# Moving four stores and six transposed loads from SyncE's DMA queue to ScalarE's in an eight-core transformer layer

## The chip, the cores and the metric

The kernel runs on the 8 cores of one Trainium2 chip. Every core computes one of the eight sequences of the batch, with the same program and without talking to the others. The metric is the device time of the slowest core in microseconds (us). Each core has TensorE (matrix products), VectorE, ScalarE, GpSimd and SyncE. SyncE only issues DMAs; ScalarE computes and can issue DMAs too, each on a queue of its own. A wait or a DMA stands in an engine's instruction queue in program order: what is behind it waits with it.

## The reference

For x of shape (8, 4096, 1024), in float32:

```
n = layernorm(x)
q = relu(n Wq + bq); k = relu(n Wk + bk); v = n Wv + bv; u = n Wu + bu     (16 heads of 64)
kv = clamp of |sum over tokens of k^T v| to 0.01..100, with its sign       (per head, 64 x 64)
a = layernorm(q kv) * ln_w + ln_b
x = x + (u * a) Wo + bo
n = layernorm(x)
h = gelu(n W1^T + scale * (n's product with m1) + b1)                      (4096 wide)
x = x + h W2^T + scale * (h's product with m2) + b2
```

Here m1 and m2 are matrices made of the products of a few rows (tokens 1 to 16) of the second n; the kernel folds them into W1 and W2.

## The kernel before

A core has 4096 tokens in 8 tiles of 512 (T = 512, t = 0 to 7), 1024 columns each. All engines run programs of their own, written out by hand, and meet at semaphores. The stages in order:

**K stage.** Each tile of x is loaded (`xa`), normalised per 128 tokens (u = 0 to 3) and kept in SBUF in bf16 (`lns`, slots by `slot(t)`). TensorE needs it transposed (`ln1[t % 2]`). For tiles 0 and 1 TensorE turns it itself; for t = 2 to 7 SyncE issues a DMA transpose from SBUF to SBUF for each u (L1561). `key_chunk(t, u)` (L440) then makes the keys, 16 matmuls per u. Between tile 1 and tile 2 TensorE makes Gram matrices for two tiles (`gram`, L459), and after tile 7 those of the other six by seven products (`gram_product`, L485), from which kv follows. ScalarE's loop over c = 0 to 23 goes with the chunks from tile 2 on: chunk c is tile 2 + c // 4, u = c % 4. Each round takes, for 3 <= c < 19, `rstd1` of a later chunk (an Ln and an Exp, L778 and L781), then `relu_k` of this chunk (L798), then `norm1` of the later chunk (L789). Loads of x for tiles 4 to 7 (L794) are issued from ScalarE's queue too. The normalised tiles are also stored to DRAM (`ln1_d`), by SyncE in `store_ln1` (L1555): tile t - 2 after the transposes of tile t for t = 4 to 7, and tiles 6 and 7 after the loop. The stores of tiles t share a semaphore `d_ls[t % 2]`. They are read back, transposed, for the next stage.

**Attention stage.** For each tile q, u, the attention product and the output projection; the second layernorm (`lnb`) is stored by SyncE to `ln3_d`, the residual to `x1_d`.

**FFN.** W1 is loaded and m1 folded in by VectorE (`fold_piece`, L1301), and W2 likewise (L1347). Tile 0 is plain (`ffn1` L549, `ffn2_plain` L566). Tile 1 has a plain FFN1. All other matrix products use Strassen-like forms with seven products instead of eight: `ffn1_products` (L721) and `ffn2_products` (L617). FFN2 of a tile runs through 14 positions (`pos`) of 16 matmuls. Their weights (sums of W2 parts) lie in DRAM (`w2p_d`), but for positions 3 and 5 that stay in SBUF, and are streamed by SyncE into a ring of five buffers of 1 MB (`load_unit`, L1628): a load waits until the buffer's earlier position has been used. The input of FFN1 for tile t is the transposed load of `ln3_d[t]` into `l3c`, which has one buffer (`turn_l3`, L1612; 1 MB). VectorE's `x_sums(t + 1)` (L1443 to L1447) reads it when the fifth of the seven products of tile t's FFN2 has been added, and FFN1 of tile t + 1 needs its results. SyncE issues the load for tile t + 1 within its loop over the positions of tile t:

```
for pos in range(8 if t == 1 else 7, 14):
    load_unit(t, pos)
    if pos == 8 and 1 < t < NT - 1:
        e.wait_ge(d_xq[C11], 16 * (t + 1))
        turn_l3(t + 1)
```

`d_xq[C11]` says that the last quarter of the residual of tile t has been loaded by GpSimd. ScalarE copies FFN1's products from PSUM (`copied`, L1019) and applies gelu (`gelus`, L1030); in FFN2 it has nothing to do.

Of the kernel before, what the change touches and what calls it, by code (L numbers as in the profile page):

```python
# [13 lines left out]
NT = 8  # L14
# [13 lines left out]
C11, C12, C21, C22 = range(4)  # L28
# [53 lines left out]
def build_nc():  # L82
# [15 lines left out]
    ln1_d = nc.dram_tensor("ln1_d", [NT, T, D], BF16, kind="Internal").ap()  # L98
    x1_d = nc.dram_tensor("x1_d", [NT, T, D], F32, kind="Internal").ap()
    ln3_d = nc.dram_tensor("ln3_d", [NT, T, D], BF16, kind="Internal").ap()  # L100
# [9 lines left out]
    def at(name, cols, dt, off):  # L110
        return nc.alloc_sbuf_tensor_at(name, [128, cols], dt, offset=off)
# [6 lines left out]
    l3c = at("l3c", 4096, BF16, L3O)  # L118
# [77 lines left out]
    def sub(buf, u):  # L196

        return buf[:, u * D:(u + 1) * D]

    def rows(d):  # L200

        return d.rearrange("(u p) c -> p u c", p=128)

    def chunks(buf):
        return buf.ap().rearrange("p (k s) -> p k s", s=T)

    def subs(buf):
        return buf.ap().rearrange("p (u c) -> p u c", c=D)
# [71 lines left out]
    def slot(t):  # L280

        return t - 2 if 2 <= t < 6 else 4 + t % 2

    def ln_rows(i):
        return lns.ap().rearrange("p (s c) -> p s c", c=1024)[:, 4 * i:4 * i + 4, :]
# [37 lines left out]
    def keyed(t, u):  # L323

        return 12 + u + 1 if t == 0 else 8 + 8 * t + 2 * u + 2
# [13 lines left out]
    d_ls = [sem("d_ls%d" % i) for i in range(2)]  # L339
# [3 lines left out]
    d_l3s, d_e1, d_e2, d_l3 = [  # L343
        sem(n) for n in ("d_l3s", "d_e1", "d_e2", "d_l3")]
    d_xq = [sem("d_xq%d" % i) for i in range(4)]
# [12 lines left out]
    v_nb, a_ln = sem("v_nb"), sem("a_ln")  # L358
# [11 lines left out]
    p_h, a_h, p_y, v_yb, v_out = [sem(n) for n in ("p_h", "a_h", "p_y", "v_yb", "v_out")]  # L370
    p_m, p_f, v_y, v_hs, v_t, v_tp = [
        sem(n) for n in ("p_m", "p_f", "v_y", "v_hs", "v_t", "v_tp")]
    p_s, a_c, v_c, a_hs, v_tt, v_xs, v_t1 = [
        sem(n) for n in ("p_s", "a_c", "v_c", "a_hs", "v_tt", "v_xs", "v_t1")]
# [399 lines left out]
    def act(e):  # L774
        def rstd1(n):
            u = n % 4
            e.wait_ge(v_m1, n + 1)
            e.activation(rst[:, u:u + 1], mv[:, 2 * u + 1:2 * u + 2], AF.Ln,  # L778
                         bias=eps_c).then_inc(a_r1, 1)
            e.wait_ge(a_r1, 2 * n + 1)  # L780
            e.activation(rst[:, u:u + 1], rst[:, u:u + 1], AF.Exp, scale=-0.5).then_inc(a_r1, 1)  # L781

        def norm1(n):
            t, u = n // 4, n % 4
            e.wait_ge(v_nb, n - 7)
            if u == 0 and t >= 6:
                e.wait_ge(p_g, 8)
                e.wait_ge(d_ls[t % 2], 16)
            e.activation(sub(ln_tm[slot(t)], u), sub(xa[t % 2], u), AF.Identity,  # L789
                         bias=nbt[:, u:u + 1], scale=rst[:, u:u + 1]).then_inc(a_ln, 1)  # L790

        def load_x(t):
            e.wait_ge(a_ln, 4 * t - 12)
            e.dma_start(out=subs(xa[t % 2]), in_=rows(x_d[t])).then_inc(d_xa[t % 2], 16)  # L794

        def relu_k(t, u):
            e.wait_ge(v_k, keyed(t, u))
            e.activation(sub(k_tm[slot(t)], u), sub(k_tm[slot(t)], u), AF.Relu).then_inc(a_k, 1)  # L798
# [36 lines left out]
        turned(1, 0)  # L835
        rstd1(5)
        relu_k(0, 0)
        turned(1, 1)
        rstd1(6)
        relu_k(0, 1)  # L840
        relu_k(0, 2)
        turned(1, 2)
        rstd1(7)
# [6 lines left out]
        for i in range(8):  # L850
# [3 lines left out]
            if i % 4 == 3:  # L854
                load_x(4 + i // 4)
        for c in range(24):
            if 3 <= c < 19:
                rstd1(13 + c)
            relu_k(2 + c // 4, c % 4)
            if 3 <= c < 19:  # L860
                norm1(13 + c)
                if c in (6, 10):
                    load_x((21 + c) // 4)
# [140 lines left out]
        def copied(t, d, i):  # L1004

            n = 8 * (t - 2) + d
            if d == 0 and i == 0:
                e.wait_ge(d_out[C12], 16 * t)
            elif d == 0 and i == 2:
                e.wait_ge(d_out[C21], 16 * t)  # L1010
            elif d == 1 and i == 0:
                e.wait_ge(d_out[C22], 16 * t)
            elif d == 1 and i == 2:
                e.wait_ge(d_out[C11], 16 * t)
            elif d == 6 and i == 2:
                e.wait_ge(a_hs, 8 * (n - 1) + 2)
            e.wait_ge(p_s, 7 * n + i + 1)
            src = (bank(4 + n % 2), bank(6 + n % 2), bank(3))[i]
            e.copy(scratch(d, i), src).then_inc(a_c, 1)  # L1019

        def gelus(t, d, i, after, upper, th):

            n = 8 * (t - 2) + d
            if d == 0 and i == 0:
                e.wait_ge(p_m, 14 * (t - 1))
                e.wait_ge(v_hs, 10 * (t - 1))
            e.wait_ge(v_c, 6 * n + after)
            for q in (0, 1):
                c = 16 * upper + 2 * d + q
                e.activation(h_sb[:, c * T + 256 * th:c * T + 256 * th + 256],  # L1030
                             scratch(d, i)[:, q * 256:(q + 1) * 256], AF.Gelu,
                             bias=b1s[:, c:c + 1]).then_inc(a_hs, 1)

        for t in range(2, NT):
            for d in range(9):
                if d:
                    gelus(t, d - 1, 1, 5, 1, 1)
                if d < 8:
                    copied(t, d, 0)
                if d:  # L1040
                    gelus(t, d - 1, 3, 6, 0, 0)
                if d < 8:
                    copied(t, d, 1)
                    copied(t, d, 2)
                    gelus(t, d, 0, 1, 0, 1)
                    gelus(t, d, 2, 3, 1, 0)
# [478 lines left out]
    def sp(e):  # L1525
# [28 lines left out]
        def store_ln1(t):  # L1554
            e.dma_start(out=rows(ln1_d[t]), in_=ln_rows(slot(t))).then_inc(d_ls[t % 2], 16)  # L1555

        for t in range(2, NT):
            for u in range(4):
                e.wait_ge(a_ln, 4 * t - 7 + u)
                e.wait_ge(p_k, keyed(t - 2, u))  # L1560
                e.dma_start(out=chunks(ln1[t % 2])[:, :, u * 128:(u + 1) * 128],  # L1561
                            in_=sub(ln_tm[slot(t)], u), transpose=True
                            ).then_inc(d_tr[t % 2][u], 16)
            if t >= 4:
                store_ln1(t - 2)
        e.wait_ge(p_k, keyed(6, 3))
        e.wait_ge(d_ls[0], 16)
        e.dma_start(out=chunks(ln1[0]), in_=ln1_d[0], transpose=True).then_inc(d_l1[0], 16)
        store_ln1(6)
        store_ln1(7)  # L1570
        e.wait_ge(p_g, 12)
        e.wait_ge(d_ls[1], 16)
        e.dma_start(out=chunks(ln1[1]), in_=ln1_d[1], transpose=True).then_inc(d_l1[1], 16)
# [7 lines left out]
        for t in range(NT):  # L1581
            if t + 2 < NT:
                e.wait_ge(p_u, 8 * t + 8)
                e.dma_start(out=chunks(ln1[t % 2]), in_=ln1_d[t + 2],
                            transpose=True).then_inc(d_l1[t % 2], 16)
# [18 lines left out]
        e.wait_ge(d_x1s[1], 64)  # L1604
        e.wait_ge(d_l3s, 128)

        def turn_l3(t):
            if t < 3:
                e.wait_ge(p_h, 32 * t)
            else:  # L1610
                e.wait_ge(p_s, 56 * (t - 2))
            e.dma_start(out=chunks(l3c), in_=ln3_d[t], transpose=True).then_inc(d_l3, 16)  # L1612

        def store_unit(pos, src):
            e.dma_start(out=w2p_d[STREAMED.index(pos)], in_=src[:]).then_inc(stored(pos)[0], 16)

        def load_unit(t, pos):

            n = RINGED.index((t, pos))
            ot, op = RINGED[n - 5]  # L1620
            if op % 2:
                e.wait_ge(p_m, 14 * (ot - 1) + op + 1)
            else:
                e.wait_ge(p_f, 7 * (ot - 1) + op // 2 + 1)
            e.wait_ge(*stored(pos))
            if ot == 1 and op < 8:
                e.wait_ge(*stored(op))
            e.dma_start(out=unit(t, pos)[:], in_=w2p_d[STREAMED.index(pos)]).then_inc(d_ul[n % 5], 16)  # L1628

        turn_l3(1)  # L1630
        e.wait_ge(v_f2, 128)
        for pos in (4, 6, 7):
            store_unit(pos, unit(1, pos))
# [5 lines left out]
        store_unit(2, unit(1, 2))  # L1639
        store_unit(1, unit(1, 1))  # L1640
        for t in range(1, NT):
            if t == 1:
                turn_l3(2)
            for pos in range(8 if t == 1 else 7, 14):
                load_unit(t, pos)
                if pos == 8 and 1 < t < NT - 1:
                    e.wait_ge(d_xq[C11], 16 * (t + 1))
                    turn_l3(t + 1)
            if t + 1 < NT:
                for pos in (0, 1, 2, 4, 6):  # L1650
                    if pos == 2:
                        e.wait_ge(d_out[C11], 16 * (t + 1))
                    load_unit(t + 1, pos)
# [150 lines left out]
    with nc.Block("main") as block:  # L1804
        block.tensor(pe)
        block.vector(dve)
        block.scalar(act)
        block.sync(sp)
        block.gpsimd(pool)
# [49 lines left out]
```

## Time and profile before

| What | us |
|---|---|
| median of 3 runs | 1427.1 |
| lowest and highest run | 1422.51 and 1530.14 |
| the profiled execution's own time | 1427.01 |
| span of its slowest core (core 7) | 1425.5 |
| spans of the other cores | 1412.5 to 1421.6 |
| TensorE busy on core 7 | 1397.0 (98%) |
| VectorE busy | 1052.0 (74%) |
| ScalarE busy | 572.6 (40%) |
| DMA | 253.25 MB, 178 GB/s over the span |

The span goes from a core's first to its last instruction; the time of an execution is that of the slowest core. In the rows, PE is TensorE, PEld its weight loads, DVE VectorE, ACT ScalarE, POOL GpSimd; SPq and ACTq are the issuing of DMAs by SyncE and ScalarE. L numbers are lines of the kernel before.

### The profile page before, as it was taken

To read this page: it belongs to the slowest core of one execution; us is meant where nothing else is said; L and a number is where in the kernel's file an instruction comes from. 1 tells how busy PE (TensorE), PEld (TensorE's weight loads), DVE (VectorE), ACT (ScalarE), POOL (GpSimd) and SP (SyncE) were. 2 spreads that over 40 slices of the span, in tenths; PEclk is the share of its full clock that TensorE was granted. 3 is DMA by queue.
4 is the path that set the end of the run, shared out by engine and by line. 5 is a ranking of instruction groups with operands and counts; after the bars stand their busy time and mean duration, and the time that the engine had idled before them with its cause. 6 is when DMAs were issued, how large, how long until landed. Compare 5 with 4: busy or idle time off the path is not lost.

```text
span 1425.5 us, 23707 instructions; the slowest of 8 cores (1412.5 to 1425.5 us)
## 1 busy us (share of the span) xinstructions
PE 1397.0 (98%) x7918; PEld 769.3 (54%) x7918; DVE 1052.0 (74%) x1578; ACT 572.6 (40%) x1029; POOL 276.5 (19%) x226
## 2 busy tenths in 40 slices
PE   7998999999999999999999999999999999999998
PEld 4443444444444444444444477377485584774863
DVE  5756794286688776876963988778797787887884
ACT  3666400545754355524024046065073280460640
POOL 0534600252345434500110000000000001000000
PEclk9999999999999999999999999999999999999999
DMA  8669854736994356478887762843925818619444
GB/s 257 210 170 244 192 112 89 192 67 175 232 217 108 119 178 176 113 160 166 150 286 235 203 211 70 249 185 119 280 104 171 281 52 257 245 63 280 162 148 177
DMA packets 140293, 253.25 MB, mean 178 GB/s; under 512 B 95376, under 2 KB 95376, under 8 KB 125584
## 3 DMA queue, kind: packets, MB, share of 16 engines
q1 hardware_dynamic: 125952, 184.63, 43.8%
q0 software_dynamic: 12112, 58.73, 17.3%
q10 hardware_dynamic: 2112, 8.39, 1.9%
q8 instruction: 67, 1.10, 0.3%
q14 instruction: 50, 0.41, 0.1%
HBM read 190.91 MB, written 62.91 MB: 178 GB/s over the span
## 4 chain that ended last, share of the span: by engine, by line
PE 89%; DMA 7%; DVE 2%; issue 1%; SPq 1%; ACT 0%; DVEq 0%; POOL 0%; ACTq 0%; POOLq 0%
PE psum L617 23%; PE psum L721 21%; PE psum L397 15%; PE psum L699 7%; PE psum L549 5%; PE psum L485 5%; PE psum L440 5%; PE psum L566 4%; DMA w<-w1t 2%; PE psum L459 2%; DMA w<-w2p_d 1%; DMA w<-w2t 1%; PE psum L526 1%; PE psum L517 1%; DMA ln<-lns 1%
## 5 line engine op out<-in xcount | busy, mean ns | idle before, releaser
L617 PE MATMUL psum<-w,hs 128*128 128x512 bf16 x1120 | 243.8, 379 | 4.6 <-DMA w<-w2p_d 4.4
L1030 ACT ACTIVATE h_sb<-x_sb,cf 128x256 bf16<-128x256 f32 x384 | 174.4, 503 | 59.7 <-DVE x_sb L1489 22.9
L1019 ACT COPY x_sb<-psum 128x512 f32<-128x512 f32 x144 | 78.5, 575 | 290.6 <-PE psum L721 290.6
L617 PEld LDWEIGHTS psum<-w,hs 128*128 128x128 bf16 x1120 | 109.2, 98 | 138.2 <-issue 7.4
L1409 DVE TENSOR_TENSOR hs<-h_sb 128x2048 bf16<-128x2048 bf16 x70 | 84.3, 1221 | 61.6 <-PE psum L617 41.8
L397 PE MATMUL psum<-ln,wu_sb 128*128 128x512 bf16 x512 | 118.7, 379 | 1.0 <-DVE prod L1267 1.0
L699 PE MATMUL psum<-wo_sb,prod 128*128 128x512 bf16 x512 | 114.1, 379 | 0.0
L397 PE MATMUL psum<-ln,wq_sb 128*128 128x512 bf16 x512 | 113.1, 379 | 0.0
L549 PE MATMUL psum<-l3c,w 128*128 128x512 bf16 x512 | 111.2, 379 | 0.8 <-DVE w L1301 0.8
L1423 DVE TENSOR_TENSOR x_sb<-psum,x_sb 128x512 f32<-128x512 f32 x140 | 90.3, 685 | 27.8 <-PE psum L617 25.3
L440 PE MATMUL psum<-wk_sb,ln 128*128 128x512 bf16 x448 | 99.7, 384 | 4.5 <-DMA ln<-lns 4.5
L721 PE MATMUL psum<-xs,w 128*128 128x256 bf16 x768 | 99.5, 273 | 0.0
L617 PE MATMUL psum<-w,h_sb 128*128 128x512 bf16 x448 | 97.8, 379 | 0.0
L950 ACT ACTIVATE h_sb<-psum,cf 128x512 bf16<-128x512 f32 x64 | 43.9, 689 | 131.2 <-PE psum L549 130.9
L721 PE MATMUL psum<-l3c,w 128*128 128x256 bf16 x768 | 91.7, 273 | 0.0
L721 PE MATMUL psum<-l3c,tr 128*128 128x256 bf16 x768 | 91.7, 273 | 0.0
L1267 DVE SCALAR_TENSOR_TENSOR prod<-psum,cf,z 128x512 bf16<-128x512 f32 x64 | 47.8, 750 | 59.3 <-PE psum L397 57.7
L1770 POOL DMA_DIRECT2D out<-x_sb x31 | 22.2, 716 | 353.7 <-DVE x_sb L1423 278.7
L549 PEld LDWEIGHTS psum<-l3c,w 128*128 128x128 bf16 x512 | 50.1, 98 | 61.5 <-issue 1.3
L397 PEld LDWEIGHTS psum<-ln,wu_sb 128*128 128x128 bf16 x512 | 50.0, 98 | 61.6 <-issue 1.5
L699 PEld LDWEIGHTS psum<-wo_sb,prod 128*128 128x128 bf16 x512 | 50.1, 98 | 60.4 <-issue 0.3
L397 PEld LDWEIGHTS psum<-ln,wq_sb 128*128 128x128 bf16 x512 | 49.9, 98 | 58.7
(149 smaller groups left out, 2192.3 us busy)
## 6 DMA issues: line engine op xcount, KB each, us to landing
w<-w2p_d SPq DMA_DIRECT2D x78, 1024.0 KB, 9.5
x_sb<-x_d POOLq DMA_DIRECT2D x32, 512.0 KB, 8.1
out<-x_sb POOLq DMA_DIRECT2D x31, 512.0 KB, 8.6
ln_d<-lns SPq DMA_DIRECT2D x8, 1024.0 KB, 8.7
xa<-x ACTq DMA_DIRECT2D x4, 2048.0 KB, 9.7
xr<-x SPq DMA_DIRECT2D x4, 2048.0 KB, 10.6
x_sb<-x SPq DMA_DIRECT2D x4, 2048.0 KB, 13.9
w<-w1t POOLq DMA_DIRECT2D x8, 1024.0 KB, 11.4
```

The costliest lines, as they stand in the source:

```text
L397: mm = e.matmul(out, w[:, k * D + j * 128:k * D + (j + 1) * 128], ch(src, k), start=(k == 0), stop=(k == 7), skip_group_check=True)
L440: mm = e.matmul(bank(2 + (n + hf) % 4), ln1[t % 2][:, k * T + u * 128:k * T + (u + 1) * 128], wk_sb[:, k * D + hf * 512:k * D + (hf + 1) * ...
L485: mm = e.matmul(gbank(p, i), x_part(m)[:, k, i * 128:(i + 1) * 128], k_part(m)[:, k, :], start=(k == 0 and m not in (6, 7)), stop=(k == 11 ...
L549: mm = e.matmul(b, chunk1(jc // 4, jc % 4, k), ch(l3c, k), start=(k == 0), stop=(k == 7), skip_group_check=True)
L566: mm = e.matmul(bank(2 * u + nh), h_sb[:, jc * T + u * 128:jc * T + (u + 1) * 128], w2_sb[s][:, kk * 512:(kk + 1) * 512], start=(n < 2 and ...
L617: mm = e.matmul(bank(2 * (i % 2) + 1 - v), a, unit(t, pos)[:, kk * 512:(kk + 1) * 512], start=(kc == 0), stop=(kc == 15), skip_group_check ...
L699: mm = e.matmul(b, prod[:, k * T + u * 128:k * T + (u + 1) * 128], wo_sb[:, k * D + hf * 512:k * D + (hf + 1) * 512], start=(k == 0), stop ...
L721: mm = e.matmul(out[:, q * 256:(q + 1) * 256], lhs(q, k), rhs(k), start=(first and q == 0 and k == 0), stop=(last and k == 3), skip_group_ ...
L1019: e.copy(scratch(d, i), src).then_inc(a_c, 1)
L1030: e.activation(h_sb[:, c * T + 256 * th:c * T + 256 * th + 256], scratch(d, i)[:, q * 256:(q + 1) * 256], AF.Gelu, bias=b1s[:, c:c + 1]).t ...
L1409: op(out, x, y).then_inc(v_hs, 1)
L1423: op(y, bank(2 * (i % 2) + 1 - v), y).then_inc(v_y, 1)
```

## The change

ScalarE issues the stores of tiles 2, 3, 4 and 5 of normalised x, in rounds c = 0, 3, 12 and 16 of its loop in the K stage. Tiles 0, 1, 6 and 7 stay with SyncE, the last two with a wait that the store before them on the same semaphore has landed. The transposed loads of ln3 for t = 2 to 7 are issued by ScalarE at the start of its FFN loop over t, that is after its last gelu of tile t - 1. For t = 2 it waits for the end of FFN1 of tile 1, for the turned load of tile 1 and for all stores of ln3; for t > 2 for the end of FFN1 of tile t - 1 (`p_s`) and for `d_xq[C11]`. SyncE keeps the load of tile 1 and has the others and their waits no more.

```
 ScalarE, K stage
+        def store_ln1(t):
+            e.wait_ge(a_ln, 4 * t - 4)
+            e.wait_ge(d_ls[t % 2], 16 * (t // 2))
+            e.dma_start(out=rows(ln1_d[t]), in_=ln_rows(slot(t))).then_inc(d_ls[t % 2], 16)
...
         for c in range(24):
+            if c in (0, 3, 12, 16):
+                store_ln1({0: 2, 3: 3, 12: 4, 16: 5}[c])
             if 3 <= c < 19:
                 rstd1(13 + c)
             relu_k(2 + c // 4, c % 4)
...
 ScalarE, FFN
+        def turn_l3(t):
+            if t == 2:
+                e.wait_ge(p_h, 64)
+                e.wait_ge(d_l3, 32)
+                e.wait_ge(d_l3s, 128)
+            else:
+                e.wait_ge(p_s, 56 * (t - 2))
+                e.wait_ge(d_xq[C11], 16 * t)
+            e.dma_start(out=chunks(l3c), in_=ln3_d[t], transpose=True).then_inc(d_l3, 16)
+
         for t in range(2, NT):
+            turn_l3(t)
             for d in range(9):
...
 SyncE, K stage
-            if t >= 4:
-                store_ln1(t - 2)
         e.wait_ge(p_k, keyed(6, 3))
         e.wait_ge(d_ls[0], 16)
         e.dma_start(out=chunks(ln1[0]), in_=ln1_d[0], transpose=True).then_inc(d_l1[0], 16)
-        store_ln1(6)
-        store_ln1(7)
+        for t in (6, 7):
+            e.wait_ge(d_ls[t % 2], 48)
+            store_ln1(t)
...
 SyncE, FFN
-        def turn_l3(t):
-            if t < 3:
-                e.wait_ge(p_h, 32 * t)
-            else:
-                e.wait_ge(p_s, 56 * (t - 2))
-            e.dma_start(out=chunks(l3c), in_=ln3_d[t], transpose=True).then_inc(d_l3, 16)
-
...
-        turn_l3(1)
+        e.wait_ge(p_h, 32)
+        e.dma_start(out=chunks(l3c), in_=ln3_d[1], transpose=True).then_inc(d_l3, 16)
...
-            if t == 1:
-                turn_l3(2)
             for pos in range(8 if t == 1 else 7, 14):
                 load_unit(t, pos)
-                if pos == 8 and 1 < t < NT - 1:
-                    e.wait_ge(d_xq[C11], 16 * (t + 1))
-                    turn_l3(t + 1)
```

## Rows read from the trace of the kernel before

**Rows 1.** The profile's page, core 7: its first line and a DMA group.

```profile
span 1425.5 us, 23707 instructions; the slowest of 8 cores (1412.5 to 1425.5 us)
...
w<-w2p_d SPq DMA_DIRECT2D x78, 1024.0 KB, 9.5
```

**Rows 2.** All cores: span, mean granted TensorE clock.

```profile
core 1: 1421.6 us, clock 0.997
...
core 6: 1417.1 us, clock 0.996
core 7: 1425.5 us, clock 0.996
```

**Rows 3.** TensorE's waits on core 7: us in total, times, longest.

```profile
PE psum L440 <- DMA ln<-lns: 4.5, 3, 2.4
PE psum L617 <- DMA w<-w2p_d: 4.4, 4, 1.7
```

**Rows 4.** TensorE's waits on core 1.

```profile
PE psum L440 <- DMA ln<-lns: 4.2, 3, 2.4
...
PE psum L617 <- DMA w<-w2p_d: 1.5, 2, 0.9
```

**Rows 5.** TensorE's waits on core 6.

```profile
PE psum L549 <- DVE w L1301: 3.7, 1, 3.7
...
PE psum L440 <- DMA ln<-lns: 0.7, 1, 0.7
```

**Rows 6.** Chain that ended last on core 7: start us, us, what.

```profile
53.96 27.63 PE psum L459 x128
...
112.79 7.12 SPq L1561
...
171.12 72.52 PE psum L485 x336
...
672.40 55.25 PE psum L566 x256
...
831.25 48.91 PE psum L721 x448
...
1372.02 48.36 PE psum L617 x224
```

**Rows 7.** SyncE's DMAs in order of time on core 7.

```profile
110.59 1.54 SPq L1555 DMA_DIRECT2D ln_d<-lns  x1
...
897.24 5.84 SPq L1612 DMA_TRANSPOSE l3c<-ln_d  x1
```

**Rows 8.** The same chain on core 0.

```profile
51.71 27.63 PE psum L459 x128
...
163.24 72.52 PE psum L485 x336
...
665.31 55.25 PE psum L566 x256
...
1359.34 48.36 PE psum L617 x224
```

**Rows 9.** DMA issues from 108 to 124 us, core 7: KB each, us to landing.

```profile
ln_d<-lns SPq DMA_DIRECT2D x1, 1024.0 KB, 14.8
```

**Rows 10.** Busy time, granted clock, DMA share, GB/s of a stretch, core 7.

```profile
123.00:137.00 14.00, 9.81 (x38) 3.82 (x36) 7.38 (x17) 7.03 (x13) 5.47 (x3) 0.88 1.18 239
```

**Rows 11.** ScalarE in order of time on core 7 (in brackets idle time before).

```profile
84.03 0.38 ACTq L794 DMA_DIRECT2D xa<-x  x1
...
109.89 0.30 ACT L778 ACTIVATE rst<-mv,epst 128x1 f32<-128x1 f32 x1 [0.68 <-DVE mv L1057]
...
934.90 0.59 ACT L1019 COPY x_sb<-psum 128x512 f32<-128x512 f32 x1 [51.77 <-PE psum L721]
```

**Rows 12.** DMA issues from 81 to 96 us, core 7.

```profile
ln<-lns SPq DMA_TRANSPOSE x2, 6.8
```

**Rows 13.** VectorE in order of time around its first read of l3c, core 7.

```profile
918.75 0.69 DVE L1443 TENSOR_TENSOR xs<-l3c 128x1024 bf16<-128x1024 bf16 x1
```

## The prediction

> **What bounds the kernel now.** I read the spans of all cores first, because the time is the slowest core's. The profiled execution took 1427.0 us: core 7's span of 1425.5 and 1.5 around it [rows 1, 2]. The median of the runs is 1427.1, so both are the same, and the sum below is made against 1427.0. The reader is to see that the spans differ although all cores run the same program: 1417.1 on core 6, 1421.6 on core 1, 1425.5 on core 7 [rows 2]. The last FFN2 products end at 1407.70 on core 0 and at 1420.38 on core 7, 12.7 us apart [rows 6, 8].
>
> Next the waits of TensorE. Core 7 lost 4.5 us to the SBUF transposes of normalised x (L440) and 4.4 us to the loads of W2 product weights (L617) [rows 3]. Core 1 shows the same two, 4.2 and 1.5 us [rows 4]. Core 6 lost 0.7 us to L440 and nothing to L617, but 3.7 us to the folding of W1 at L549, which the change doesn't touch [rows 5].
>
> Then the chain, to measure stages and not only waits. The matrix part from the first Gram matmul (L459) to the Gram products (L485) contains the whole K stage. It took 171.12 - 53.96 = 117.16 us on core 7 and 163.24 - 51.71 = 111.53 us on core 0 [rows 6, 8]. The FFN, from L566's start to the end of the last L617 group, took 1420.38 - 672.40 = 747.98 us on core 7 and 1407.70 - 665.31 = 742.39 us on core 0 [rows 6, 8]. Those two stages hold 11.2 of the 12.7 us. Everything else is TensorE at work; nothing in this change shortens that.
>
> **Part 1, four stores leave SyncE's queue in the K stage.** Before, the store of tile 2 was issued at 110.59, between the transposes of tile 4 and those of tile 5 [rows 7]. Its 1 MB landed only 14.8 us later [rows 9], since ScalarE had started the 2 MB load of tile 6 just before. The transposes behind it on the same queue held SyncE for 7.12 us for one piece and appear in the chain [rows 6]. In 123 to 137 us the DMA engines are oversubscribed (1.18), TensorE is busy 9.81 of 14 us and its granted clock is 0.88 [rows 10]. So the stage loses 5.6 us against core 0 where the wait rows differ only by some 3.6: the rest is matmuls at the lower clock and restarting.
>
> Now the moves. Tile 2's store goes to c = 0 of ScalarE's loop, right after the load of tile 5 at 84.03 [rows 11]; tile 3's to c = 3, about 96 us; tile 4's to c = 12 and tile 5's to c = 16, about 126 and 140 us (a chunk takes 16 matmuls, about 3.45 us, which is the distance of ScalarE's rounds at 109.89 and the next). What collided at 110.59 is thus done by 100. The transposes of tile 5 then meet only the load of tile 6. The nearest row for that case is the pair of transposes from 81 to 96 us beside the load of tile 5: 6.8 us to landing [rows 12]. The first of tile 5 is issued at 112.8 at the latest, lands by 119.6, and TensorE comes for it at about that time; the others follow one chunk apart. Value taken: the whole 5.6 us on core 7, and another 0.7 to 0.9 that even the undisturbed cores lose, the bounds being 0 (the stall moves to tile 6, rival 1) and 6.5.
>
> What it costs. ScalarE issues four DMAs. One cost it 0.38 us (a load, row of L794) and one cost SyncE 1.54 us when transposes were ahead of it [rows 7, 11]. On ScalarE's own ring no transposes are ahead, so I take the small end, 0.4 to 0.6 us. Behind each stand rstd1, relu_k and norm1 of the round, and for them VectorE's next sums, the transposes and TensorE. A round has idle time of 0.68 us before the Ln [rows 11], which covers 0.6; at 1.54 each store would push the round by 0.86. The waits cost nothing: a_ln is ScalarE's own count, eight norms further on, and the store of two tiles before was issued at least 35 us earlier against 14.8 to land. On SyncE the stores of 6 and 7 now wait for those of 4 and 5, issued some 27 us before; behind them stands only the turned load of ln1 tile 1, for the stage after. Sum: 0, bounds 0 and 3.4 (4 x 0.86).
>
> The Trainium skill (DMA: Bandwidth & Descriptors, Rules for kernel authors) says that spreading DMAs over SP, ACT and GpSimd brings no bandwidth, as they share the same 16 engines, and saves only issue time. By it a store put in the other ring at the same moment would gain nothing; here it is also put at another moment. What it would make of the other part is rival 2.
>
> **Part 2, six turned loads of ln3 leave SyncE's queue.** Before, SyncE waited at position 8 of each FFN2 for the quarter C11 of the residual tile, then issued the turned load: 897.24, taking 5.84 us, to 903.08 [rows 7]. The weights of positions 9 to 13 stand behind both. Position 9's ring slot is free when position 2 has been used. The FFN2 of tile 2 starts where the FFN1 before it ends, at 831.25 + 48.91 = 880.16, and an undisturbed FFN2 takes 48.36 us for 14 positions, 3.45 each [rows 6]. So position 2's buffer is free at 890.5 and position 9 is wanted at 911.2. Before, its load had 8 us for a transfer of 9.5 us median [rows 1]; after the change it has 20.7 us. Position 10 is free at 897.4 instead of 903, and wanted at 914.7. The DMA load itself doesn't shrink, but 1 MB moves from a full stretch into one in which SyncE stood waiting. Value taken: all 5.6 us on core 7 [rows 6, 8]; bounds 0 and 5.6. Cores that lost nothing gain nothing.
>
> What it costs. ScalarE issues what cost SyncE 5.84 us [rows 7]. It does so after its last gelu, before the first copy of the next tile, and it sat idle for 51.77 us there, until 934.90 [rows 11]. The wait for C11 ends at 897.2, so 31 us of cover remain after 903; cost 0. The first of the six goes with the start of FFN2 of tile 1, with the same cover. TensorE needs the gelus at positions 0 and 1, and these are issued ahead of the wait. VectorE first reads l3c at 918.75 [rows 13], when it has finished other work, and didn't wait for it: between the end of the issue at 903.1 and that lie 15.7 us, in which the transfer may become slower beside weight loads before anything waits.
>
> **The sum.** Core 7: 1425.5 - 5.6 - 0.9 - 5.6 = 1413.4. Core 1, by its wait rows alone: 1421.6 - 4.2 - 1.5 = 1415.9 at most. Core 6: 1417.1 - 0.7 = 1416.4, since its 3.7 us at L549 stay. So core 6, or whichever core draws the long wait at L549, is late next: 1416.4 + 1.5 = 1417.9, **1418 us**, 0.6% less than before. If no core draws that wait, 1413.4 to 1415.9 plus 1.5 is left, hence 1415 to 1417; small new waits lead to 1421.
>
> **Rivals.**
> 1. The K stage's stall moves instead of going: the load of tile 7 and the stores of tiles 4 and 5 lie in the stretch of the transposes of tiles 6 and 7, 123 to 151 us, where the engines are already oversubscribed [rows 10]. For it speaks that tile 4's store comes some 19 us earlier than before; against it that core 0 had a store directly ahead of these transposes and still lost only what the 111.53 contain. Core 7 then ends at 1425.5 - 5.6 = 1419.9, time 1421.4.
> 2. The ring is not what counts in the FFN: all loads share 16 engines and the turned load slows the weights beside it as much as it held them behind it. That is the page's rule at work. The K part still gains 5.6: 1419.9, time 1421.4. Against it: SyncE stood still for some 10 us before 897 with a free slot.
> 3. Both parts move nothing, because the late cores are late from traffic of their neighbours: 1427.
> 4. Slower: ScalarE is held at the stores. Place: rounds 0, 3, 12, 16. It decides from an issue longer than the 0.68 us of idle time. At 1.54 us each the rounds slip 3.4 us, VectorE's sums with them, the transposes of tiles 6 and 7 come late and the stalls of core 7 stay: 1427.0 + 3.4 = 1430.4.
>
> **How the numbers follow.** Forecast 0.62 (own range 1413 to 1421), rival 1 0.14, rival 2 0.09, rival 3 0.09, rival 4 0.06. The range 1411 to 1427 takes in forecast, rivals 1 and 2 and part of 3; its low end allows all of both bounds on every core and a luckier start. A measurement of this kernel can tell about 2% (28 us) from no change. The cores are 12.7 us apart, so faster by over 2% would need more than all stalls together: 0.01. Slower by over 2% would need 28 us, eight times rival 4's slip: 0.02. The rest is within 2%: 0.97.
>
> **What would show it.** In the changed profile: the wait of L440 on ln at most 1 us on every core, L459's start to L485's start 110.6 to 111.6 us on all, granted clock 1.00 in 123 to 137; FFN 742.4 us on all cores, no wait of L617 on w2p_d; position 9's load some 13 us after FFN2's start; ScalarE's idle time before L1019 merely split by the turned load; spans within 5 us. Wrong would be: L440 waits in tile 6 or 7 (rival 1), L617 waits as before (rival 2), ScalarE's Ln following late after a store of over 0.7 us (rival 4), or VectorE waiting for l3c at L1443.

## The result, and the profile after

The changed kernel takes 1501.3 us (median of 7 runs, the lowest 1479.6) against 1423.8 before. It is 1.0423 times as long, 95% interval 1.0364 to 1.0482: 4% slower, where 0.6% faster was forecast. That ratio is made over the runs in which neither die (cores 0 to 3, cores 4 to 7) was behind the other at a lower clock; the profiled execution below, 1497.4 us, is not one of them, but that of e2, which shows the same events, is.

All cores, span and granted clock. Before, they were within 13 us of each other; now half of them end at 1417.7 to 1421.0 and the others up to 78 us behind the earliest:

```profile
core 0: 1419.3 us, clock 0.995
core 1: 1435.3 us, clock 0.994
core 2: 1421.0 us, clock 0.996
core 3: 1417.7 us, clock 0.996
core 4: 1486.1 us, clock 0.976
core 5: 1419.9 us, clock 0.999
core 6: 1442.1 us, clock 0.988
core 7: 1495.7 us, clock 0.973
```

TensorE's waits on core 7 (us in total, times, longest). Of [rows 3] the wait for the transposes fell from 4.5 to 2.3 us, and the wait for W2's weights rose from 4.4 to 68.4 us, in three pieces:

```profile
PE psum L617 <- DMA w<-w2p_d: 68.4, 3, 29.4
...
PE psum L440 <- DMA ln<-lns: 2.3, 1, 2.3
```

The chain on core 7 shows where (start us, us, what), beside [rows 6]:

```profile
53.74 27.63 PE psum L459 x128
...
168.12 72.52 PE psum L485 x336
...
832.25 48.91 PE psum L721 x448
881.16 24.19 PE psum L617 x112
905.47 42.80 DMA w<-w2p_d
948.51 12.32 PE psum L617 x48
...
1106.99 17.28 PE psum L617 x80
1124.42 32.85 DMA w<-w2p_d
...
1162.64 22.66 another core or an unknown queue
```

The last line is the third of the waits, 22.9 us, put down to w2p_d in the list of waits. The undisturbed FFN2 stages stand in the same chain with 48.35 us; the one that begins at 881.16 lasts until 960.8. ScalarE and its queue on core 7 in that time (idle time before in brackets), for [rows 7, 11]:

```profile
897.99 38.82 ACTq L1049 DMA_TRANSPOSE l3c<-ln_d  x1
961.80 0.59 ACT L1026 COPY x_sb<-psum 128x512 f32<-128x512 f32 x1 [77.69 <-PE psum L721]
```

and VectorE's first read of l3c, for [rows 13] (in the changed kernel this line is L1461, and the turned load L1049):

```profile
947.75 0.69 DVE L1461 TENSOR_TENSOR xs<-l3c 128x1024 bf16<-128x1024 bf16 x1 [28.40 <-DMA l3c<-ln_d]
```

The turned load, 5.84 us to issue before, took 38.82, and 49.6 to land. A ring is the DMA queue that one issuing engine fills: q10 is ScalarE's, q1 SyncE's, q0 GpSimd's. What the DMA engines did from 897 to 948 us on this core (queue: packets, MB, share of the time of 16 engines; then issues with KB each and median us to landing):

```profile
DMA packets 5083, 7.16 MB, mean 140 GB/s; under 512 B 4241, under 2 KB 4241, under 8 KB 4433
...
q10 hardware_dynamic: 4128, 1.05, 75.6%
q1 hardware_dynamic: 742, 5.33, 37.6%
...
w<-w2p_d SPq DMA_DIRECT2D x6, 1024.0 KB, 42.6
out<-x_sb POOLq DMA_DIRECT2D x2, 512.0 KB, 42.0
l3c<-ln_d ACTq DMA_TRANSPOSE x1, 49.6
```

And on core 5 of the same execution, where TensorE had no wait in this stretch, from 888 to 938 us:

```profile
DMA packets 6188, 13.89 MB, mean 278 GB/s; under 512 B 4367, under 2 KB 4367, under 8 KB 4879
...
q1 hardware_dynamic: 1481, 10.70, 61.5%
q10 hardware_dynamic: 4128, 1.05, 11.9%
...
w<-w2p_d SPq DMA_DIRECT2D x9, 1024.0 KB, 7.4
...
l3c<-ln_d ACTq DMA_TRANSPOSE x1, 13.5
```

The same 4128 packets of the same 1.05 MB took 11.9% of the engines' time on one core and 75.6% on the other, over some 50 us each. The engines on core 7 were not idle, they were busy and moved half as much. What was in flight beside the turned load, SyncE's weights and GpSimd's stores of the output, took 42 us and more in the median to land. I call this the collapse. The trace's single packets show its form: 4096 of the 4128 have 256 bytes, and the median one took 18 ns on both cores; but on core 7 498 of them took over 500 ns, on core 5 18. It doesn't come each time: core 7 had it in two of its six turned loads issued by ScalarE (median issue 8.2 us, longest 38.8), core 5 in none.

The clock on core 7 followed (stretch: its length, busy time of PE, PEld, DVE, ACT and POOL, granted clock, DMA share, GB/s):

```profile
920.00:948.00 28.00, 0.00 (x0) 0.00 (x0) 0.24 (x1) 0.00 (x0) 0.00 (x0) 0.53 1.17 114
960.00:1000.00 40.00, 40.00 (x365) 35.55 (x364) 35.59 (x57) 29.94 (x66) 0.72 (x1) 1.00 0.25 96
```

From 897 to 920 us it had been 1.00. From 920 to 948 TensorE did nothing and the granted clock was 0.53, mostly the lower of its two levels (2.4 and 1.2 GHz); from 960, with TensorE busy again, it was 1.00. So the lower mean clock of core 7 in the first fence comes, in this stretch, with the wait and not ahead of it.

By stages, core 7 lost 69.2 us in the FFN and 4.0 in the middle stage, and gained 2.8 in the K stage; its span grew by 70.2. Over all cores (FFN here and below goes from the first start of L566 to the start of the last matmul of L617, so that the prediction's 742.39 is 742.1 here and its 747.98 is 747.8):

```
             K stage (L459 to L485)      FFN (L566 to the last start of L617)
before       111.3 to 117.2              742.1 to 747.8
changed      113.8 to 117.0              742.1 to 817.0
```

The K stage's slowest core is as slow as before, and the four cores that had passed it in 111.3 to 111.6 us now take 113.8 to 116.1.

### The profile page after: what moved, and what is told of

The parts are those of the page before. It is cut to its first block, busy times and chain, and to the rows that moved or that the text cites. A ratio compares the mean times of both kernels' runs of the same rounds, so it can differ in the third digit from the quotient of the medians.

```text
span 1495.7 us, 23719 instructions; the slowest of 8 cores (1417.7 to 1495.7 us)
## 1 busy us (share of the span) xinstructions
PE 1402.4 (94%) x7918; PEld 770.9 (52%) x7918; DVE 1052.5 (70%) x1578; ACT 571.2 (38%) x1029; POOL 276.4 (18%) x226
## 4 chain that ended last, share of the span: by engine, by line
PE 82%; DMA 11%; DVE 2%; another core or an unknown queue 2%; issue 1%; POOL 1%; ACT 0%; SPq 0%; DVEq 0%; POOLq 0%; ACTq 0%
PE psum L617 21%; PE psum L721 20%; PE psum L397 14%; PE psum L699 6%; DMA w<-w2p_d 5%; PE psum L440 5%; PE psum L485 5%; PE psum L549 4%; PE psum L566 4%; DMA w<-w1t 3%; PE psum L459 2%; DMA w<-w2t 1%; DMA bk_b<-cst_bc 1%; PE psum L526 1%
## 5 line engine op out<-in xcount | busy, mean ns | idle before, releaser
L617 PE MATMUL psum<-w,hs 128*128 128x512 bf16 x1120 | 249.2, 385 | 68.4 <-DMA w<-w2p_d 68.4
L617 PEld LDWEIGHTS psum<-w,hs 128*128 128x128 bf16 x1120 | 110.8, 99 | 205.8 <-issue 77.7
L440 PE MATMUL psum<-wk_sb,ln 128*128 128x512 bf16 x448 | 97.8, 379 | 3.6 <-DMA ln<-lns 2.3
L617 PE MATMUL psum<-w,h_sb 128*128 128x512 bf16 x448 | 97.8, 379 | 0.0
L721 PEld LDWEIGHTS psum<-xs,w 128*128 128x128 bf16 x768 | 75.1, 98 | 10.0
```

The lines of the kernel that those rows point to most:

```text
L440: mm = e.matmul(bank(2 + (n + hf) % 4), ln1[t % 2][:, k * T + u * 128:k * T + (u + 1) * 128], wk_sb[:, k * D + hf * 512:k * D + (hf + 1) * ...
L617: mm = e.matmul(bank(2 * (i % 2) + 1 - v), a, unit(t, pos)[:, kk * 512:(kk + 1) * 512], start=(kc == 0), stop=(kc == 15), skip_group_check ...
L721: mm = e.matmul(out[:, q * 256:(q + 1) * 256], lhs(q, k), rhs(k), start=(first and q == 0 and k == 0), stop=(last and k == 3), skip_group_ ...
```

## Experiments

Three theories. **A**: a turned load on one ring and weight loads on another at the same time is what collapses; in the kernel before, SyncE's own order kept the two kinds apart. **B**: both parts cost, the stores by holding ScalarE. **C**: a turned load that ScalarE issues is slow by itself. All ratios are to the kernel before, run beside it, with 95% intervals; stage times are those of one profiled execution each.

**e1, the stores alone.** The turned loads are back with SyncE:

```
 ScalarE
         for t in range(2, NT):
-            turn_l3(t)
...
 SyncE
+                if pos == 8 and 1 < t < NT - 1:
+                    e.wait_ge(d_xq[C11], 16 * (t + 1))
+                    turn_l3(t + 1)
```

> Only the four stores of normalised x go to ScalarE's queue; the turned loads of ln3 stay with SyncE. Theory A (the slowdown comes from the turned loads running beside the weight loads on another ring): FFN stage (start of L566 to end of the last L617) 742 to 748 us on every core as before, time within 1418 to 1432. The stores by themselves do little: K stage (first L459 to first L485) 114 to 117 us on all cores, as in the changed kernel, against 111.3 to 117.2 before, so the slowest core gains nothing. Theory B (both parts cost, the stores by holding ScalarE): time 1435 or more and K stages over 120 us.

Measured: 1431.5 us, ratio 1.0013 (0.9988 to 1.0038). FFN 742.1 to 748.6 us. K stage 114.3 to 119.2 us: no core passes it in under 114.3. So this part of the change is worth nothing: the stall has moved, in the manner of rival 1. B falls.

**e2, the turned loads alone.** The stores are back with SyncE:

```
 ScalarE
-            if c in (0, 3, 12, 16):
-                store_ln1({0: 2, 3: 3, 12: 4, 16: 5}[c])
...
 SyncE
+            if t >= 4:
+                store_ln1(t - 2)
```

> Only the six turned loads of ln3 go to ScalarE's queue. Theory A: all of the loss comes back, 1480 to 1520 us, with a few turned loads whose issue takes over 30 us and single waits of L617 on w2p_d of 20 to 30 us, on some cores and tiles and not on others; K stages as before, 111 to 117. Theory B: about half of the loss, 1450.

Measured: 1476.4 us, ratio 1.0309 (1.0240 to 1.0377), somewhat less than A gave it. FFN 742.1 to 742.2 us on four cores, 767.1, 777.3, 778.8 and 783.5 on the others, whose longest turned loads took 29.5 to 47.2 us to issue. On core 5 (durations in ns: least, median, most):

```profile
L1042 ACTq DMA_TRANSPOSE l3c<-ln_d x6: 4142/10650/47224, 783.9 to 1314.1; - x6
```

This part makes the loss. Its ratio is a little below the 1.0423 of both parts together and the intervals just touch; whether the stores add to the loss when the turned loads have moved too isn't shown.

**e3, the turned loads by ScalarE, but not beside weight loads.** e2 and this, on SyncE:

```
+            if t == 1:
+                e.wait_ge(d_l3, 48)
             for pos in range(8 if t == 1 else 7, 14):
                 load_unit(t, pos)
+                if pos == 8 and 1 < t < NT - 1:
+                    e.wait_ge(d_l3, 16 * (t + 2))
```

> As e2, but SyncE waits until the turned load has landed before it issues the weights of position 9 (of position 8 in the first tile), so that the two rings never carry both at the same time. Theory A (two rings at once): no issue of a turned load over 10 us, waits of L617 on w2p_d back to the size of the kernel before or some us more, since position 9 starts at about 905 instead of 903 us: 1422 to 1435. Theory C (a turned load issued by ScalarE is slow by itself): issues over 30 us stay, time stays 1480 or more.

Measured: 1436.7 us, ratio 1.0057 (1.0028 to 1.0086). The longest issue of a turned load on any core is 6.4 us. On core 5:

```profile
L1042 ACTq DMA_TRANSPOSE l3c<-ln_d x6: 4017/5717/6206, 790.8 to 1296.1; - x6
```

C falls: ScalarE issues a turned load as fast as SyncE does, when SyncE's ring is quiet. The 0.6% left fits what the held weights cost, waits of L617 up to 6.3 us on a core against 4.4 before: SyncE now waits for the landing, where in the kernel before it went on after the issue.

**e4, the roles swapped.** The turned loads are with SyncE as before, and ScalarE, idle in FFN2, issues the weights of positions 9 to 13:

```
 ScalarE
+            if t < NT - 1:
+                for pos in range(9, 14):
+                    load_unit(t, pos)
 SyncE
             for pos in range(8 if t == 1 else 7, 14):
-                load_unit(t, pos)
+                if pos < 9 or t in (1, NT - 1):
+                    load_unit(t, pos)
```

> The turned loads stay with SyncE; ScalarE issues the weight loads of positions 9 to 13 of tiles 1 to 5 of the product form (counted from the second such tile), each as soon as its buffer is free. The two kinds run at once on two rings as in the changed kernel, with the roles swapped. Theory A: the collapse returns, now in SyncE's turned loads (over 30 us to issue in some of them), time 1470 to 1520. Theory C (ScalarE's issuing is what is slow): no turned load over 10 us, 1412 to 1430.

Measured: 1492.6 us, ratio 1.0386 (1.0305 to 1.0466). Now it is SyncE's turned load that takes up to 44.5 us to issue. Core 7 from 1312 to 1362 us:

```profile
q1 hardware_dynamic: 4208, 1.65, 69.5%
q10 hardware_dynamic: 684, 4.97, 44.4%
...
w<-w2p_d ACTq DMA_DIRECT2D x4, 1024.0 KB, 45.7
...
l3c<-ln_d SPq DMA_TRANSPOSE x1, 51.4
```

It is the picture of the changed kernel with q1 and q10 exchanged. Which of the two engines issues what makes no difference that these runs show.

**e5, plain copies in the place of the turned loads.** FFN1 of tiles 2 to 7 then computes with data that are not transposed. e2 with

```
-            e.dma_start(out=chunks(l3c), in_=ln3_d[t], transpose=True).then_inc(d_l3, 16)
+            e.dma_start(out=subs(l3c), in_=rows(ln3_d[t])).then_inc(d_l3, 16)
```

> As e2, but the six loads of ln3 that ScalarE issues are plain copies of the same 1 MB, not transposes, so FFN1 of tiles 2 to 7 computes with untransposed data (the output of these tiles is not the reference's). Theory A1 (a transpose beside bulk loads on another ring is what collapses): no wait of L617 on w2p_d over 8 us, FFN stage 742 to 748 us on all cores, 1415 to 1432. Theory A2 (any two HWDGE rings with work at once collapse): waits of 20 us and more stay, 1465 to 1500.

Measured: 1427.1 us, ratio 0.9986 (0.9961 to 1.0011). FFN 742.1 to 742.6 us on all cores, no wait of L617 on w2p_d. Each plain load takes 0.37 us to issue, on core 6:

```profile
L1042 ACTq DMA_DIRECT2D l3c<-ln_d x6: 374/374/403, 783.4 to 1286.7; - x6
```

Two rings with work at once are harmless here; what collapses has the transposed load in one of them. The plain copy differs from it in one thing more: its 1 MB goes in 528 packets (core 7, 890 to 940 us) and not in 4128. Whether a plain load in as many small packets would collapse too wasn't tried, so the transposing itself and the packets of 256 bytes that come with it stay unseparated.

**e12, a short overlap.** e3, with SyncE waiting only before position 11, so that positions 9 and 10 may be in flight beside the turned load:

```
-                if pos == 8 and 1 < t < NT - 1:
+                if pos == 10 and 1 < t < NT - 1:
                     e.wait_ge(d_l3, 16 * (t + 2))
```

> As e3, but SyncE waits for the turned load's landing only before position 11's weights, so that those of 9 and 10 may be in flight on its ring beside the turned load on ScalarE's; at most 2 MB are ahead of or beside it instead of up to 5. If a single bulk load beside a transpose on another ring is enough for the collapse: turned loads of over 30 us and 1450 to 1490 as in e2. If it needs weight loads that keep coming while the transpose runs: no issue over 14 us, waits of L617 of 0 to 4 us per core, 1418 to 1432.

Measured: 1465.8 us, ratio 1.0246 (1.0195 to 1.0296). The overlap with one or two loads is enough. FFN 766.2 to 784.1 us on four cores. The longest issue on any core is 27.5 us, short of the 30 expected and of the 47.2 where the weights kept coming (e2), so in these profiles a short overlap gave a smaller collapse. On core 7 the turned load at 898.40 took 24.8 us, and the next 7.9:

```profile
898.40 24.77 ACTq L1042 DMA_TRANSPOSE l3c<-ln_d  x1
1025.94 7.92 ACTq L1042 DMA_TRANSPOSE l3c<-ln_d  x1
```

**e6, the gain that was sought, in one ring.** The kernel before, with the turned load one position later:

```
-                if pos == 8 and 1 < t < NT - 1:
+                if pos == 9 and 1 < t < NT - 1:
```

> The kernel before, with the turned load one position later on SyncE's own queue, behind the weights of position 9 and ahead of those of 10. If the same ring keeps the two kinds apart, no turned load takes over 14 us to issue and the wait of SyncE for C11 no longer stands ahead of position 9's weights: waits of L617 on w2p_d at most 2 us on all cores, FFN at most 745 us, 1415 to 1426. If what collapses is any overlap of a turned load with a weight load in flight, whatever the ring, waits of 20 us return and the time is over 1450.

Measured: 1425.6 us, ratio 0.9981 (0.9957 to 1.0006). FFN 742.1 to 742.9 us on all cores; the only wait of L617 on w2p_d left is 0.3 us on one core. On core 5 in the second of the product tiles:

```profile
888.69 7.23 SPq L1628 DMA_DIRECT2D w<-w2p_d  x3
901.26 5.61 SPq L1612 DMA_TRANSPOSE l3c<-ln_d  x1
907.02 16.52 SPq L1628 DMA_DIRECT2D w<-w2p_d  x6
```

Position 9's weights go out ahead of the turned load, the others behind it. So the second theory of this run falls too: weights ahead of and behind a turned load in the same ring brought no collapse. And the 5.6 us of the FFN were to be had, by this order. The time hardly shows it, as other stages then set the slowest core: core 7 of this execution, 1428.9 us, lost 118.6 in the K stage and 508.6 in the middle one.

**e8, the stores out of the way.** The kernel before, with the stores of tiles 2 to 5 issued by SyncE behind all transposes of the K stage:

```
-            if t >= 4:
-                store_ln1(t - 2)
+        for t in (2, 3, 4, 5):
+            if t == 5:
+                e.wait_ge(d_ls[1], 32)
+            store_ln1(t)
```

> The kernel before, with the stores of tiles 2 to 5 of normalised x issued by SyncE after all transposes of the K stage (about 157 us), so that no store is near the transposes. If the stores are what delays them: L440 waits on ln at most 1 us and K stage 111 to 112 us on all cores, 1415 to 1425. If it is mainly the 2 MB loads of x on ScalarE's ring beside the transposes on SyncE's: L440 still waits 2 to 5 us, K stage 114 to 117, as in e1, 1422 to 1431.

Measured: 1422.6 us, ratio 0.9962 (0.9939 to 0.9984). K stage 110.5 to 113.3 us, against 111.3 to 117.2 (and up to 120.1 in the profiles of e2 to e6, whose K stage is the same as before): the stores were most of what delayed the transposes. The worst core still waits:

```profile
PE psum L440 <- DMA ln<-lns: 2.4, 2, 1.7
```

**e9, the K stage in one ring.** e8, and the loads of x for tiles 4 to 7 move from ScalarE to SyncE:

```
+            if t < 6:
+                e.wait_ge(a_ln, 4 * t - 4)
+                e.dma_start(out=subs(xa[t % 2]), in_=rows(x_d[t + 2])).then_inc(d_xa[t % 2], 16)
```

> As e8, and the loads of x for tiles 4 to 7 are issued by SyncE behind the transposes of the tile two before, so that the K stage has loads, transposes and stores on one ring. If two rings at once are what slows the transposes here too: K stage 110.6 to 112 us on all cores, no wait of L440 on ln over 1 us, 1413 to 1423. If a 2 MB load ahead in the same ring holds them as long (2 MB at 330 GB/s is 6.4 us): L440 waits of 1 to 4 us stay, 1420 to 1430.

Measured: 1424.1 us, ratio 0.9973 (0.9951 to 0.9994). K stage 110.5 to 110.8 us on six cores, 111.8 and 112.3 on two; one wait of L440 on ln, 1.2 us. The stage is a little better than in e8, the time isn't different.

**e10 and e11, both together.** e10 is e9 with e6's order, e11 is e8 with e6's order; no other edit.

> e9 and e6 together: the K stage's x loads, transposes and stores on SyncE's ring with the stores last, and the turned load behind position 9's weights. If the two savings add: K stage 110.5 to 112.5 and FFN 742 to 743 us on all cores; what is left between the cores is the wait of L549 on the folded W1 (middle stage 500 to 508), so 1413 to 1422, ratio 0.992 to 0.997. If what the late cores lose is set by something else than these waits: 1424 and no difference from e9.

> e8 and e6 together: as e10, but the x loads of tiles 4 to 7 stay on ScalarE's ring. K stage 110.5 to 113.5, FFN 742 to 743, 1414 to 1422; within 2 us of e10.

Measured: e10 1421.0 us, ratio 0.9958 (0.9941 to 0.9976); e11 1421.3 us, ratio 0.9970 (0.9953 to 0.9987). Both are faster than the kernel before by 0.3 to 0.4%, within the times expected, and not told apart from each other or from e8. The stages came out less clean than expected: K stage 110.5 to 114.4 and 110.5 to 113.0; the FFN is 742.1 to 742.4 on six cores of each, but 743.1 and 744.9 on e10's others and 745.7 and 745.6 on e11's, which e6 alone hadn't shown. Not all of that is weights: on the core with 745.7 TensorE waited 2.9 us in L617 for VectorE's additions and not for w2p_d. What is left between the cores is mostly the middle stage, 500.0 to 505.3 and 500.0 to 509.2.

## Why the prediction was wrong

**The step that failed** is the cost of part 2: "15.7 us, in which the transfer may become slower beside weight loads before anything waits", so that nothing was charged, and rival 2, "the turned load slows the weights beside it as much as it held them behind it", priced at 1421.4. Both treat DMA work as a sum that sharing can only reorder: a load of 1 MB costs what it costs. The runs showed that it isn't a sum. Beside bulk loads on another ring the transpose's packets can take some six times the engines' time (75.6% against 11.9% of equal stretches), and what is in flight takes 40 to 50 us to land; on core 7 the FFN lost 69.2 us where nothing was charged. My row for a transpose beside another ring's load was 6.8 us [rows 12], a short piece of 128 tokens in the K stage; I used it there and had no row for 1 MB in the FFN, and I put no bound above. The profile before couldn't show one, because SyncE's order kept turned loads and weight loads in one ring, one behind the other; that absence called for a wide range on the slow side, not for 0.02.

**Cover on ScalarE: right, and beside the point.** It was idle for 51.77 us before and for 77.69 now, and its issue of 38.82 us fitted in. VectorE, which I had named as next, did wait for l3c, 28.40 us.

**The FFN's potential: right in size.** 742.39 us was taken as what an undisturbed core needs, and e6 brings all eight cores to 742.1 to 742.9. The mechanism, position 9's weights held behind the wait for C11 and the turned load, is what e6 removes; with the same order e10 and e11 still had up to 745.7 us. A slip in the argument against rival 2: SyncE stood still for some 10 us before 897, but with a free slot, by the prediction's own 890.5, for under 7 of them.

**The K stage: wrong.** Forecast was a gain of 5.6 us on the slowest core, because "the transposes of tile 5 then meet only the load of tile 6", with rival 1 at 0.14. The stall moved, as rival 1 said, but to the last piece of tile 5 and not to tiles 6 and 7. The late stores were to be blamed, as e8 shows (117.2 down to 113.3 at worst), but two of the four went beside other transposes. On core 3 of the changed kernel the last transpose of tile 5 stands between the load of tile 7 and tile 4's store, both on ScalarE's ring (issued at 121.3 and 123.1). In its chain the piece between takes 12.91 us to land:

```profile
121.75 12.91 DMA ln<-lns
```

and TensorE comes for it 3.4 us too early:

```profile
134.98 5.30 PE L440 MATMUL psum<-wk_sb,ln 128*128 128x512 bf16 x16 [3.40 <-DMA ln<-lns]
```

The same core had waited 1.0 us in all before.

**The stores' issue: mis-sized.** Taken at 0.4 to 0.6 us with 1.54 as the upper end; measured 0.39 in the median on every core, and at most 2.51, for the first on core 7, right behind the load of tile 5:

```profile
84.33 2.51 ACTq L799 DMA_DIRECT2D ln_d<-lns  x1
86.94 1.06 ACT L803 ACTIVATE keys<-keys 128x1024 bf16<-128x1024 bf16 x1 [3.21 <-issue]
```

It put off one relu of keys; TensorE didn't wait between 84 and 110 us.

**The rule that was weighed.** The Trainium skill (DMA: Bandwidth & Descriptors, Rules for kernel authors) says that spreading DMAs over the issuing engines brings no bandwidth; e5, with no loss and a gain within noise, agrees. The same section of the Trainium skill says, where it warns of two transposes that spoil each other's data, that a transpose next to ordinary DMAs needs nothing. For the time the measurement decides: next to ordinary DMAs of the other ring it cost TensorE up to 29.4 us at a stroke.

**What stays open.** Why some of a transpose's packets (498 of 4096, against 18) take over 500 ns beside bulk packets of another ring isn't shown; the trace has the packets' time and not its cause. The Trainium skill (DMA: Bandwidth & Descriptors, Queues, rings and completion order) says that each DMA engine takes turns between rings packet by packet and goes through one ring in order, which would fit a penalty for some changes between the kinds; no run here isolates it. Nor is it shown why it strikes some cores and tiles and not others: about four of the eight cores were hit in each profile, and not the same four. The profiles do show a pattern. Taking the cores as neighbours 0 and 1, 2 and 3, 4 and 5, 6 and 7, in the profiles of e2 and e12 exactly one of each two was hit, the one that had come later to its FFN; in those of the kernel before, e1 and e3 the FFN's small losses fell in the same way (before: cores 1, 2, 4 and 7). The changed kernel and e4 keep to it less strictly (in the one 6 and 7 were both hit, in the other 2 and 3). Rival 3's neighbours may thus have a part in which core is hit; no run here changed only the neighbour. GpSimd's stores and loads, on a third ring, ran beside turned loads in every version, with no issue of a turned load over 13 us in e6; why those are spared, by their number or their kind, wasn't tried.

## What to carry to other kernels

When a large DMA transpose and bulk loads run at the same time, try them on one ring first, or hold one kind until the other has landed: in this kernel their order in a single queue was protection as well as delay. If a transpose stands ahead of a load that is wanted early, move the load ahead of it in the same queue. When a change makes two kinds of transfer overlap for the first time, no row of the old profile prices that; leave the range open on the slow side, and look at the share of the engines' time for equal packets, not only at the GB/s.

## What the runs showed of the hardware

- A transpose of 1 MB from DRAM (4096 packets of 256 bytes and 32 of 4) took 4 to 14 us to issue before, and in the changed kernel 13.5 to land on an undisturbed core; beside weight loads on the other ring it took up to 38.8 us (changed kernel), 47.2 (e2) and 44.5 (e4) to issue, and the two looked at took 49.6 and 51.4 to land, the first with 140 GB/s on all engines together against 278.
- A plain copy of the same 1 MB on the same ring in the same place cost nothing that could be measured (0.9986, 0.9961 to 1.0011), and 0.37 us to issue; it has 528 packets.
- No difference shows between the transpose on ScalarE's ring and on SyncE's (1.0309 and 1.0386, intervals overlapping), and one or two loads of 1 MB beside it are enough (1.0246).
